# Cross attention with mean and spread: another order of two ScalarE steps, and another rotation of the score banks

## What was changed

`square_v` for the next head comes behind `take_pv` in ScalarE's order, no longer ahead of it. The banks of the score tiles rotate through 0, 1, 2 over all 64 tiles of a group, where they had started again at bank 0 in each phase of eight; tile 63 takes bank 1, so that the next group can start at bank 0.

```diff
-TILES_PER_PHASE = 8
 def bank_of(i):
-    return i % TILES_PER_PHASE % 3
+    return 1 if i == TILES_PER_GROUP - 1 else i % 3
...
                             mean_squared(g - 2)
-                        if p == 0 and has_head(g, j + 1):
-                            square_v(g, j + 1)
                         if p == 0 and j:
                             take_pv(g, j - 1)
                         if p == 0 and not j and exists(g - 1):
                             take_pv(g - 1, GH - 1)
+                        if p == 0 and has_head(g, j + 1):
+                            square_v(g, j + 1)
```

## The computation

```python
q = einsum('oc,bct->bot', Wq, x) + bq;  k = ... Wk, kv ...;  v = ... Wv, kv ...
attn = softmax(einsum('bhqd,bhdk->bhqk', q * scale, k))
mean = einsum('bhqk,bhkd->bhqd', attn, v)
ex2  = einsum('bhqk,bhkd->bhqd', attn, v * v)
std  = sqrt(relu(ex2 - mean * mean))
out  = (instance_norm(x) * std + mean) * mask
```

## Where the time went without the edit

| | |
|---|---|
| median of 3 | 2594.63 us (2593.94 to 2595.92) |
| the profiled execution's own time | 2595.92 us |
| its span in the profile | 2594.1 us |
| busy: TensorE / VectorE / GpSimd / ScalarE | 97% / 82% / 72% / 63% |
| chain that ended last: pv / qk_max / score matmuls | 35% / 20% / 18% of the span |

### Its profile

How to read it: one execution, slowest core, us unless ns; L and a number is a source line. 1 busy time by engine, 2 the same in 40 slices (tenths; PEclk the granted TensorE clock), 3 DMA queues, 4 the chain that set the end, 5 groups by cost and what they waited for, 6 DMA issues and landing times.

```text
span 2594.1 us, 46851 instructions
## 1 busy us (share of the span) xinstructions
PE 2528.4 (97%) x11008; PEld 1469.4 (57%) x11008; DVE 2118.8 (82%) x3336; ACT 1630.6 (63%) x2983; POOL 1865.0 (72%) x791
## 2 busy tenths in 40 slices
PE   7999999989999999999999999999999999999994
PEld 5888888765555555555555555555555555555541
DVE  6555555559999999999999999999999899999984
ACT  4333333226677777777677777777777777777774
POOL 1000000017899999999999999999999999999992
PEclk9999999989999999999999999999999999999997
DMA  7666666633333334333334433334334333333332
GB/s 251 230 229 228 225 229 227 216 108 83 97 100 100 99 99 110 102 99 107 99 103 108 108 107 99 99 107 106 103 103 103 101 102 108 101 99 99 99 85 74
DMA packets 220423, 327.75 MB, mean 126 GB/s; under 512 B 90401, under 2 KB 140577, under 8 KB 220385
## 3 DMA queue, kind: packets, MB, share of 16 engines
q1 hardware_dynamic: 220384, 327.29, 42.9%
HBM read 190.58 MB, written 101.97 MB: 113 GB/s over the span
## 4 chain that ended last, share of the span: by engine, by line
PE 75%; issue 1%; DMA 1%; ACT 0%; DVE 0%; POOL 0%; POOLq 0%; SPq 0%; ACTq 0%; DVEq 0%
PE pv L848 35%; PE qk_max L139 20%; PE score L836 18%; PE qk_max L862 2%; DMA recip<-recip_rows 0%; DMA recip_rows<-recip_m 0%; ACT probs L910 0%; POOLq L656 0%; DMA v_sb_<-v_rows 0%; SPq L787 0%; POOL mean_ L1108 0%; POOL sq L1109 0%; ACT sq L940 0%; DMA recip_mask<-mask_rows 0%; DMA sum_rows<-sum_sb 0%
## 5 line engine op out<-in xcount | busy, mean ns | idle before, releaser
L149 DVE TENSOR_REDUCE maxima<-qk_max 128x1 f32<-128x512 f32 x2048 | 1249.9, 682 | 157.4 <-PE qk_max L139 147.3
L910 ACT ACTIVATE probs<-score 128x512 f32<-128x512 f32 x2048 | 1030.5, 623 | 239.1 <-PE score L836 232.3
L848 PE MATMUL pv<-probs,vv_sb 128*64 128x512 f32 x4096 | 936.7, 599 | 0.0
L1091 POOL TENSOR_TENSOR last<-last,probs 128x1024 f32<-128x1024 f32 x378 | 901.1, 2384 | 32.4
L139 PE MATMUL qk_max<-k_sb,q_sb 97*128 97x512 f32 x2048 | 837.8, 410 | 9.2 <-PEq L210 6.8
L836 PE MATMUL score<-q_sb,k_sb 99*128 99x512 f32 x2048 | 817.1, 400 | 3.3 <-ACT probs L910 3.3
L1087 POOL TENSOR_TENSOR last<-probs 128x1024 f32<-128x1024 f32 x126 | 299.7, 2378 | 619.3 <-ACT probs L910 619.3
L848 PEld LDWEIGHTS pv<-probs,vv_sb 128*64 128x64 f32 x4096 | 271.6, 137 | 527.5 <-issue 481.3
L139 PEld LDWEIGHTS qk_max<-k_sb,q_sb 97*128 97x128 f32 x2048 | 389.5, 190 | 290.4 <-issue 213.7
L992 DVE TENSOR_REDUCE first<-probs 128x512 f32<-128x1536 f32 x256 | 484.6, 1893 | 15.6 <-ACT probs L910 15.4
L836 PEld LDWEIGHTS score<-q_sb,k_sb 99*128 99x128 f32 x2048 | 389.9, 191 | 114.4 <-ACT probs L910 39.2
(11 more groups left out here) (73 smaller groups left out, 1698.7 us busy)
## 6 DMA issues: line engine op xcount, KB each, us to landing
q_sb<-q_hi SPq DMA_DIRECT2D x256, 128.0 KB
k_sb<-k_hi SPq DMA_DIRECT2D x256, 128.0 KB
raw<-x SPq DMA_DIRECT2D x32, 512.0 KB, 7.0
raw<-kv SPq DMA_DIRECT2D x32, 512.0 KB, 3.3
q_hi<-out_hi SPq DMA_DIRECT2D x32, 512.0 KB, 2.7
q_lo<-out_lo SPq DMA_DIRECT2D x32, 512.0 KB, 4.0
k_hi<-out_hi SPq DMA_DIRECT2D x32, 512.0 KB, 2.7
k_lo<-out_lo SPq DMA_DIRECT2D x32, 512.0 KB, 3.6
```

What stands on the lines that cost most here:

```text
L149: dve.tensor_reduce(self.maxima[:, at:at + 1], self.qk_max[:, (n // 2 + 1) % 2, n % 2, :], AX_X, ALU.max).then_inc(self.max_taken, 1)
L848: mm = pe.matmul(pv[64 * half:64 * half + 64, :], vv_sb[:, j, kt, :], probs[:, j % 2, kt, cols], start=(kt == 0), stop=(kt == KT - 1))
L910: act.activation(probs[:, j % 2, kt, cols], score[:, bank_of(i), :], ACT.Exp, scale=SCALE).then_inc(probs_ready, 1)
L1091: pool.tensor_tensor(last5[:, :], last5[:, :], probs[:, j % 2, kt, :], ALU.add).then_inc(last_added, 1)
```

## On the chip

The edit cost 2.4% of the run time.

The kernel after takes 2657.99 us as the median of 4 runs (2657.04 to 2658.33), the kernel before 2595.28 us (4 runs, 2593.94 to 2596.1). The ratio is 1.0242, with a 95% interval of 1.0224 to 1.0260: 62.7 us slower. The profiled execution's span is 2657.1 us.

What follows compares the result with a forecast made beforehand. The prediction took TensorE as the bound, busy 500 of 500 us in the attention stage. Its terms, 2594.6 + 48 (later exponentials) + 16 (tile 63), gave 2659 us; it forecast 2655 us, range 2628 to 2680 us.

Steps and rivals of the forecast that it cites:

- The delay of the first exponential: On ScalarE after take_pv, the two copies ahead of the exponentials start the first one at 1523.32, 0.44 us later.
- The slack: At TensorE's weight load for score 7, which needs exponential 4, only 0.06 us of delay is free.
- The loss in one head: In the half-head after take_pv, TensorE slips 0.38 us; over 127 heads this makes 48 us.
- TensorE never gets it back: After the half-head with take_pv, TensorE has no later slack, so the 0.38 us slip per head stays lost.
- Tile 63: It shares bank 1 with tile 61 and waits one exponential longer, 0.49 us in each of 32 groups: 16 us.
- The rotation gives nothing at phase starts: There the rotation looks back one tile further, but 3.65 us of pv products already covered the wait: no gain.
- The opposite case: Score 7 to pv gap closes from 0.32 to 0.24 us, 256 times, 20 us: 2574 us; chance of faster 0.03.

## Afterwards

### Why the prediction was right, and where its terms were off

The main cause: the change starts the exponentials 0.46 us later behind the pv matmuls, on the loop in which TensorE waits for a PSUM bank and ScalarE frees it, and that loop takes only some 0.14 us of delay before TensorE loses time. With only the order changed, the kernel took 2641.84 us against 2595.58 us: 46.3 us of the 62.7 us. The rest is tile 63: with the order changed and that tile left in the rotation the kernel took 2641.73 us, 16.3 us under the changed kernel's 2657.99 us.

Below, a half-head is a phase of eight score tiles, measured from the start of one block of 16 pv matmuls to the start of the next; one half-head of each head has exponentials that follow take_pv. Its usual length is 7.52 us.

- **The delay of the first exponential.** The prediction had 0.44 us, from two copies that each hold the next instruction back by 0.30 us and a take_pv that does so by 0.49 us. Measured: take_pv to the first copy 0.49 us, then 0.31 us twice, first exponential 1.11 us after take_pv for 0.65 us before, 0.46 us more. Before the change that 0.65 us was not ScalarE's own pace: the exponential had to wait for score 0, whose matmul ended at 1522.85. So some 0.15 us of the shift was free room, and the two copies of 0.61 us cost 0.46 us. In head 0 of a group take_pv starts 0.08 us later, and there the exponential followed it after 0.57 us. Counted from the first maxima matmul of the phase, the first exponential started at 0.77 us in every head before the change, which is what a wait for score 0 would give. The Trainium skill, ScalarE: Activation LUTs, "What ACT_TABLE_LOAD costs", gives 186 ns + 0.833 ns an element for an activation with immediate operands and an overlap of some 93 ns between two in a row; the trace agrees, with 0.60 us for 512 elements, 0.41 us for 256, and starts 0.31 us apart.
- **The slack.** The prediction took the tighter of two margins, 0.06 us: the weight load of score 7 started at 1525.50, exponential 4 ended at 1525.44. At score 3, where the waiting begins after the change, the same rows give 0.15 us (1523.63 - 1523.48). What counts is how much delay of the exponentials the stream of matmuls takes without growing longer, and four measured pairs give it: with only the squaring copy behind take_pv the delay is 0.15 us in heads 1 to 3 and 0.23 us in head 0, and the half-heads grew by 0.03 us or less and by 0.09 us; with both copies there it is 0.46 us and 0.54 us, and they grew by 0.31 and 0.39 us. So about 0.14 us is free and each further 0.1 us costs 0.1 us. That is a threshold and not a share for each copy; the kernel with the one copy behind took 2604.41 us, 8.8 us more, where both took it 46.3 us.
- **The loss in one head was mis-sized by a fifth.** The prediction took delay less slack, 0.38 us, at the weight load and let the matmuls slip by as much. Measured between pv starts: 7.83 us for 7.52 us, 0.31 us, in heads 1 and 2 of a group, and 7.91 us, 0.39 us, in head 0. What waits is the weight load, which normally starts 0.23 us ahead of its matmul: the load of score 3 came 0.35 us late, the recorded start of its matmul only 0.11 us, and the next maxima matmul 0.22 us. The loads of the next four scores waited 0.19 us each and brought it to 0.31 us, since an exponential comes every 0.48 to 0.49 us and a maxima and score pair undisturbed every 0.47 us. Head 0 loses 0.08 us more with its take_pv that starts 0.08 us later behind the maxima matmul; why it does was not tried. That weights are loaded ahead, beneath the matmul that runs, is also what the Trainium skill, TensorE: Matmul & The Clock Gate, "Step-by-step: what each phase is for", describes; here the lead of 0.23 us is what went first.
- **A term that was missing.** The half-head behind the square root, with its two table loads of 1.28 us, grew from 7.66 to 7.77 us. ScalarE runs without a gap there, so a late exponential in the half before it is passed on to the next. 0.11 us in 30 groups is 3 us. With the copies moved into that very stretch, it grew by 0.60 us and the kernel took 2615.42 us against 2594.73 us, although every other half-head was as before. It had no slack at all: in the kernel before, this half was already 0.14 us longer than the usual 7.52 us, with score loads that waited for exponentials.
- **TensorE never gets it back.** True: the halves without take_pv are neither shorter nor longer than before (7.52 us, and 9.39 us for the one with the sums' matmuls), but for the one behind the root, which grew. TensorE was busy 500 of 500 us before and 497.7 after, in a stretch in which it did 3% fewer matmuls. The Trainium skill, Perfetto Trace Analysis, "Identifying the Most-Contended Engine", says that the busy share of matmuls does not tell how close a kernel is to its roofline, as matmuls are pipelined; this case agrees, since 3% fewer matmuls left a mark of 0.5% in it. The idle time in front of the score weight loads showed it: 204.9 us for 39.2 us.
- **Tile 63.** The prediction put one exponential spacing, 0.49 us, on each of 32 groups, 16 us. On top of the new order it was that (8.32 us for 7.83 us in that half, 16.3 us in all). Alone, with the bank rule changed and the order left, it cost 0.37 us a group and 11.1 us in all: its load came 0.49 us late, and the load's lead took up the rest. Part of the 62.7 us thus belongs to the two together: 46.3 + 11.1 = 57.4 us.
- **The rotation gives nothing at phase starts.** True: two kernels with the new order that differ only in the rotation (starting again each phase, or running through the group) took 2641.84 and 2641.73 us. The 3.65 us of pv matmuls cover every wait there. The prediction said that the rotation looks back one tile further at a phase's start; that is so for the first two tiles (three tiles for two), while the third looks back three tiles for five, which changed nothing either.
- **The opposite case**, a kernel made faster, had a gap of 0.32 us between the last score and pv close to 0.24 us. It did not: it is 0.32 us in the undisturbed halves after the change too (1548.03 to 1548.35), and 0.34 us in the delayed ones.

The time was forecast at 2655 us (the sum of the terms was 2659, and no reason was given for the 4 us less) and measured at 2658 us. That it came so near is in part luck, since two misses cancel: 48 us were forecast for the order and 46.3 us measured, of which the halves that follow take_pv make 42 us (0.39 + 3 x 0.31 us, in 32 groups), and the half behind the root, which the prediction did not have, 3 us.

### What to carry to other kernels

An engine that is idle for a third of the span can still have none where it counts: look at what stands between the event that releases it and its first result that the bottleneck waits for, and fill its idle time only ahead of such an event. In this kernel independent work placed behind the wait cost the bottleneck all that exceeded the slack, every time around; the same work ahead of the wait was free there, as ScalarE still idled for 2.26 us behind it, and taking it away from that place left the half-heads at 7.52 us. With a ring of three buffers, compare the end of the read with the start of the refill three tiles on, in each kind of phase (here also the one behind the table loads), and put an irregular step of the ring where a long block of other work covers it.

### What the runs showed of the hardware

The two half-wide copies of ScalarE are recorded with 0.48 us each when they follow an exponential and 0.41 us when they follow take_pv, while the next instruction starts 0.30 to 0.31 us later in both cases. So a duration in the profile can shift with the neighbours without any change in pace; distances between starts are what to add up. I had not expected that a score load held back by 0.35 us delays the stream of matmuls by 0.22 us at first and 0.31 us by the end of the phase.
